# A two-layer graph network on one core: the gating's maximum by lane beside all expert units, its sums in PSUM, and thirteen tiles of expert rows fetched early

## The chip, the cores and the metric

One core of a Trainium2 chip runs the whole program. The metric is the device time of one execution in microseconds (us). The kernel before took 5134.38 us (median of three runs, 5131.2 to 5140.59). The profiled execution is a run of its own; its times are in the section on the profile.

## The reference, cut to what matters

3125 nodes carry 256 features. The program computes two layers. Layer 0: a weighted sum over 53125 edges and a linear attention, then a mixture of four experts whose gate is itself a small graph attention. Layer 1: a linear map per relation (six), a sum over the 53125 edges by relation, an attention over the six relations, another linear attention, and a mixture of eight experts. What changes lies in layer 0's gate and between it and layer 1's edge sum:

```python
h = (x_flat @ W_gat).reshape(M, HEADS, NUM_EXPERTS)           # 3125 x 4 heads x 4
a_src, a_dst = (h * att_src).sum(-1), (h * att_dst).sum(-1)
e = leaky_relu(a_src[src] + a_dst[dst], 0.2)                  # 32768 edges and 3125 loops
e_max = segment_max(e, dst)
ee = exp(e - e_max[dst])
denom = segment_sum(ee, dst)
agg = segment_sum(h[src] * (ee / denom[dst])[:, :, None], dst) + b_gat
scores = layernorm(agg, ln_gamma, ln_beta).reshape(M, HEADS, NUM_EXPERTS).mean(1)
topk_s, topk_i = top_k(scores, 2); w = softmax(topk_s)
for ei in range(4):                                           # every expert for every node
    out += where(topk_i == ei, w, 0).sum(-1)[..., None] * (gelu(x @ W1[ei] + b1[ei]) @ W2[ei] + b2[ei])
```

## The kernel before, in words

The nodes stand as 25 tiles of 125 rows. Edge lists are sorted into tables beforehand: each table has tiles of 128 edges, one edge per partition ("lane"), and all edges of a tile go to nodes of one node tile. `tab[:, t, 0]` is the source row of each lane's edge, `tab[:, t, 1]` its place in the node tile, and `tb[0, t]` the number of the node tile, read into registers by `tile_numbers` (line 473), four at a time. The gate's table `by_key` has 288 tiles; the table of layer 1's edges, `by_rel`, has 576.

The program is a row of blocks, one per phase, each with a queue of instructions for every engine, and a barrier of all engines at its end. Where a block has a job for GpSimd, that engine scatters edge records of `by_rel` into a table in DRAM, one indirect DMA per column of 128 records (line 222, 416 columns in all). `scatter` ends by waiting until its columns have landed, so a block lasts at least as long as its job. The phases that the change touches, in order:

- `layer_norm_stats` of the gate (line 106): statistics of 25 tiles on VectorE while SyncE's queue loads W_gat and the weights of the four experts. No job.
- `project` (730): normalises, transposes and multiplies 25 tiles by W_gat. Job: columns 0 to 88.
- a block of `gating` (lines 1566 to 1595): a_src, a_dst, the rows to be sent (h, a_src, and a_src split into three bf16 parts) and their store to DRAM. No job.
- `gat_max` (1140): for each group of four edge tiles GpSimd gathers rows of 32 values; ScalarE casts the parts, TensorE turns them so that edges lie along the free axis (line 1243) and spreads each head's row over 125 partitions (1250, 1255); VectorE makes a penalty for edges of other nodes (1290), takes the maximum along 128 edges in one custom instruction per tile and head (1313) and folds it into `top` at a register's address (1297). Beside each group runs one expert unit, that is one expert on one node tile: hidden layer (1096), gelu on ScalarE (1114), output (1106), bias on VectorE (1121), store by SyncE. The 72 groups hold 72 of the 100 units.
- a short block for the node's own edge (1598 to 1622).
- `gat_spread` (1337): gives each edge the a_dst and the maximum of its node: a one-hot in bf16 on VectorE (1373), turned by TensorE (1423), copied out as f32 by ScalarE (1400), and multiplied in f32 with the eight values of the node tile at a register's address (1436). The last 28 units run here. Job: 88 to 240.
- `gat_weights` (1456): exp and weighted rows.
- `gat_sum` (1480): an f32 one-hot (1503) times 20 values per edge in f32 (1538) gives per-tile sums in PSUM, and VectorE adds each to `part` at a register's address (1514). Job: 240 to 376.
- a block that makes the gates, then `experts0_sum` (1695): five loads bring the 12.8 MB of expert outputs back from DRAM, VectorE adds 100 weighted pieces to x (1720). Job: 376 to 416.
- statistics and `project` of layer 1; a block that stores x and loads Wm (2731 to 2741), `fold_context` (893), a block that clears `sT` and reloads the table of `by_rel` (2750 to 2762), `mix_weights` (1724), and then layer 1's edge sum.

The loops of `gat_max`, `gat_spread` and `gat_sum` are hardware loops over 18 rounds of four groups. The order in each queue is the order of the source.

## Time and profile before

| | |
|---|---|
| median of three runs | 5134.38 us |
| the profiled execution, whole | 5123.54 us |
| its span, first to last instruction | 5121.8 us |
| TensorE matmuls, busy | 3502.9 us (68%), 18856 |
| VectorE, busy | 2531.1 us (49%) |
| GpSimd, busy | 2135.5 us (42%) |
| ScalarE, busy | 938.4 us (18%) |
| mean granted TensorE clock | 0.802 of full speed |

The span is read by stretches: each phase is a stretch of its own, and in each another engine or the DMA is the last to finish. A busy time is that of the whole stretch; "granted clock" is the share of TensorE's full 2.4 GHz, 0.50 being its lower level of 1.2 GHz. Time in which an engine's queue reads registers or computes addresses is not counted as busy; the profile shows it as "issue" in front of the instruction.

### The profile page before, as it was taken

The numbers are of one execution on the slowest core, as the hardware profiler recorded it, in microseconds if no ns is written. First come the engines' busy times: TensorE is split into PE (matmuls) and PEld (weight loads), VectorE is DVE, ScalarE is ACT, GpSimd is POOL, SyncE is SP. The second block draws the span as 40 slices with busy tenths as digits, with TensorE's granted clock in tenths as the row PEclk, the third lists the DMA queues.
The fourth block names the chain that finished last, engine by engine and source line by source line (L and its number), as shares of the span: only waits on it lengthen the run. The fifth ranks groups of instructions, "written<-read, shape, count | busy, mean of one in ns | idle before, by whom it ended". The sixth has DMA issues, their size and how long they took to land. (4 is left out here: it accounts for less than half of the span.)

```text
span 5121.8 us, 75735 instructions
## 1 busy us (share of the span) xinstructions
PE 3502.9 (68%) x18856; PEld 2747.4 (54%) x18857; DVE 2531.1 (49%) x9477; ACT 938.4 (18%) x2192; POOL 2135.5 (42%) x2227
## 2 busy tenths in 40 slices
PE   1855536666358888965097477777769999559595
PEld 0542324444346667965044366666657767359484
DVE  4367947887246774455443456666543333141101
ACT  0300000000123333300011011111113333116242
POOL 2766757776555555654300466666530000000202
PEclk7977778887579999755599678787779999779797
DMA  1100023334111120000233233333960000230112
GB/s 50 26 2 4 2 78 101 106 106 89 38 22 29 29 27 23 13 1 1 118 94 104 79 93 98 92 99 94 87 60 5 5 6 5 83 117 0 41 33 68
DMA packets 198746, 272.29 MB, mean 53 GB/s; under 512 B 75442, under 2 KB 159522, under 8 KB 197112
## 3 DMA queue, kind: packets, MB, share of 16 engines
q0 software_dynamic: 91392, 146.81, 14.3%
q1 hardware_dynamic: 107241, 124.28, 7.7%
q8 instruction: 33, 0.54, 0.0%
q14 instruction: 80, 0.66, 0.0%
HBM read 204.90 MB, written 65.97 MB: 53 GB/s over the span
## 5 line engine op out<-in xcount | busy, mean ns | idle before, releaser
L1793 POOL DMA_INDIRECT r_gath<-transformed,tab_c x576 | 548.3, 952 | 391.8 <-PE r_prod L1934 236.3
L222 POOL DMA_INDIRECT table_wc<-wc_rec,wc_addr x416 | 405.7, 975 | 333.8 <-issue 125.6
L1934 PE MATMUL r_prod<-r_hot,r_gath 128*128 128x125 f32 x2304 | 408.6, 340 | 188.1 <-DVE r_hot L1846 144.4
L222 POOL DMA_INDIRECT table_ka<-ka_rec,ka_addr x416 | 404.4, 972 | 247.7 <-issue 125.3
L529 POOL DMA_INDIRECT ag_gath<-support,ka_tab x448 | 425.5, 950 | 178.1 <-issue 135.5
L1934 PEld LDWEIGHTS r_prod<-r_hot,r_gath 128*128 128x128 f32 x2304 | 375.4, 249 | 220.1 <-DVEq L1861 134.8
L2507 POOL DMA_INDIRECT by_expert<-f_nodes,f_pos x25 | 29.5, 1179 | 952.2 <-DVE f_pos L2482 944.9
L1855 DVE TENSOR_TENSOR r_sT<-r_sT,r_prod 128x250 f32 x576 | 239.4, 416 | 344.3 <-issue 158.9
L681 PE MATMUL ag_prod<-ag_gath,ag_hot 128*125 128x256 f32 x896 | 278.7, 466 | 183.0 <-DMA ag_gath<-support,ka_tab 179.9
L1192 POOL DMA_INDIRECT bm_gath<-gat_rows,kb_tab x288 | 271.7, 943 | 197.7 <-ACT b_ge L1209 127.9
L681 PEld LDWEIGHTS ag_prod<-ag_gath,ag_hot 128*125 128x125 f32 x896 | 192.2, 224 | 258.8 <-DMA ag_gath<-support,ka_tab 221.1
L1313 DVE CUSTOM_DVE_ANT_0 bm_junk<-bm_wide,bm_pen 125x128 bf16<-125x128 f32 x1152 | 265.1, 286 | 92.6 <-PE bm_wide L1255 91.5
L2058 PE MATMUL r_pqk<-r_sc_T,r_w 128*128 128x375 f32 x800 | 261.9, 485 | 18.0 <-ACT r_sc_T L2127 17.9
L554 DVE TENSOR_TENSOR x<-x,ag_prod 125x256 f32 x448 | 188.1, 420 | 98.0 <-PE ag_prod L681 66.2
L154 ACT ACT_TABLE_LOAD x4 | 5.1, 1283 | 1188.8 <-PEq L64 1188.8
L2339 PE MATMUL f_hid<-f_rT,f_w 128*128 128x128 f32 (+1 forms) x1824 | 218.8, 279 | 1.9 <-ACT f_rT L2365 1.9
L2339 PEld LDWEIGHTS f_hid<-f_rT,f_w 128*128 128x128 f32 x1824 | 214.2, 195 | 4.4 <-ACT f_rT L2365 2.8
L2058 PEld LDWEIGHTS r_pqk<-r_sc_T,r_w 128*128 128x128 f32 x800 | 151.0, 191 | 114.8 <-ACT r_sc_T L2127 18.1
L1106 PE MATMUL bm_y<-b_w,bm_hT 128*125 128x256 f32 x576 | 169.5, 445 | 33.5 <-ACT bm_hT L1114 26.5
L1538 PE MATMUL bs_pa<-b_ge,bs_hot 128*125 x576 | 133.2, 378 | 85.5 <-DVEq L1517 69.0
L544 DVE TENSOR_SCALAR ag_hot<-ramp,ka_tab 128x125 f32<-128x125 f32 x448 | 162.0, 363 | 36.4 <-PEq L64 36.4
L878 PE MATMUL c_po<-c_w,c_xTc 128*125 128x512 f32 x400 | 177.6, 597 | 1.1 <-ACT c_xTc L815 1.1
(563 smaller groups left out, 7111.1 us busy)
## 6 DMA issues: line engine op xcount, KB each, us to landing
transformed<-c_tr SPq DMA_DIRECT2D x75, 250.0 KB
e_y<-expert_out SPq DMA_DIRECT2D x5, 2500.0 KB
r_gath<-transformed,tab_c POOLq DMA_INDIRECT x576, 2.8
expert_out<-bm_ys SPq DMA_DIRECT2D x72, 125.0 KB
f_wd<-in_L_ffn_Wd_dram SPq DMA_DIRECT2D x8, 1024.0 KB
ag_gath<-support,ka_tab POOLq DMA_INDIRECT x448
table_ka<-ka_rec,ka_addr POOLq DMA_INDIRECT x416, 2.1
table_wc<-wc_rec,wc_addr POOLq DMA_INDIRECT x416, 2.1
```

Of the source, the lines that this page charges most:

```text
L222: nc.gpsimd.indirect_dma_start(self.table, bass.IndirectOffsetOnAxis(ap=self.addr[:, c:c + 1], axis=0), self.rec[:, c, :], None).then_inc( ...
L529: nc.gpsimd.indirect_dma_start(gath[:, b, t % G, :], None, source, bass.IndirectOffsetOnAxis(ap=tab[:, t, 0:1], axis=0)).then_inc(gathered ...
L554: nc.vector.tensor_tensor(a, a, prod[k % 2][j // 2][0:P, j % 2, :], ALU.add).then_inc(summed, 1)
L681: ins = nc.tensor.matmul(prod[k % 2][j // 2][0:P, j % 2, :], hot[:, g, j, :], gath[:, g, j, :], start=True, stop=True)
L878: ins = nc.tensor.matmul(bank(s, b)[:, 0:n], xTc[:, s, k, :], w_sb[:, k, 512 * b:512 * b + n], start=(k == 0), stop=(k == KC - 1))
L1192: nc.gpsimd.indirect_dma_start(gath[:, b, t % G, :], None, source, bass.IndirectOffsetOnAxis(ap=tab[:, t, 0:1], axis=0)).then_inc(gathered ...
L1313: ins = nc.vector.tensor_tensor_reduce(junk[:, c, j, :], wide[c][:, e], pen[:, s, e], 1.0, FAR, ALU.add, ALU.max, best[:, s, c, j:j + 1])
L1793: nc.gpsimd.indirect_dma_start(gath[:, b, t % G, :], None, source, bass.IndirectOffsetOnAxis(ap=tab[:, t, 0:1], axis=0)).then_inc(gathered ...
L1855: nc.vector.tensor_tensor(a, a, prod[g % 2][:, j, :], ALU.add).then_inc(summed, 1)
L1934: ins = nc.tensor.matmul(prod[g % 2][:, j, h * P:(h + 1) * P], gath[:, b, j, h * 128:(h + 1) * 128], hot[:, b, j, :], start=True, stop=True)
L2058: ins = nc.tensor.matmul(pqk[i % 2][:, :], w[:, k, c * 128:(c + 1) * 128], sc_T[:, s, k, 3 * P * hh:3 * P * (hh + 1)], start=(k == 0), sto ...
L2339: ins = nc.tensor.matmul(self.hid[s][m // 4][:, m % 4, :], self.w1[:, k, m * 128:(m + 1) * 128], self.rT[:, k, :], start=(k == 0), stop=(k ...
```

## The change

- The rows sent hold 20 values and no bf16 parts. `gat_max` keeps, for every node tile and head, an array `acc` of 128 lanes by 125 nodes. ScalarE makes a tile's penalty by lane (Square of 2^55 times the distance between node number and the lane's own place: zero at the lane's node, huge elsewhere), and VectorE does per tile and head one `scalar_tensor_tensor`: penalty minus the lane's a_src, minimum with `acc` at a register's address, in place. After the last tile TensorE turns the 25 x 4 arrays and VectorE reduces them. All 100 expert units run beside it, spread evenly over the 288 tiles, each buffer of theirs doubled. No loops are left.
- `gat_spread` has no units; the eight values per node go as three bf16 parts, so that its second matmul is bf16 with 24 columns, and VectorE sums the three parts. Numbers of the next group are read ahead.
- `gat_sum` splits the 20 values into three bf16 parts (ScalarE and VectorE in turn, in nine pieces of 32 tiles), and adds all tiles by matmul into one PSUM tensor at a register's address.
- SyncE loads the expert rows of node tiles 0 to 12 from `gat_spread` on; `experts0_sum` loads the other twelve in three parts.
- The job's columns: 0 to 16 in the statistics, 16 to 88 in `project`, 88 to 104 in the block behind it, 104 to 184 in `gat_spread`, 184 to 248 in `gat_sum`, 248 to 280 in `experts0_sum`, 280 to 416 in layer 1's `project`.
- x is stored and Wm loaded behind the weights of layer 1's statistics; `fold_context` waits for them. The clearing of `sT`, the reload and `mix_weights` are one block.

```diff
@@ gat_max, scalar
+            for t in range(T):
+                if t >= NP:
+                    act.wait_ge(least, H * (t - NP + 1))
+                nc.scalar.activation(pen[:, t % NP, :], cn["ramp"][:, 0:P], ACT.Square, bias=away[:, t:t + 1], scale=AWAY
+                                     ).then_inc(pen_made, 1)
+                for n in gelu_at.get(t, ()):
+                    ffn.gelu(act, n)
@@ gat_max, tensor
+            ffn.hidden(pe, 0)
+            for n in range(ffn.count):
+                if n + 1 < ffn.count:
+                    ffn.hidden(pe, n + 1)
+                ffn.output(pe, n)
+            pe.wait_ge(all_least, 1)
+            for b in range(NT):
+                if b >= 4:
+                    pe.wait_ge(reduced, b - 3)
+                for h in range(H):
+                    ins = nc.tensor.matmul(turn[b % 4][:, h, :], acc[:, b, h, :], cn["ident"][:, :], start=True, stop=True)
@@ gat_max, vector
+            nc.vector.memset(acc[:, :, :, :], 1.0e38).then_inc(cleared, 1)
+            for k in range(groups):
+                numbers = ahead
+                if k + 1 < groups:
+                    ahead = numbers_of(k + 1)
+                dve.wait_ge(gathered[k % NG], 16 * G * (k // NG + 1))
+                for j in range(G):
+                    t = k * G + j
+                    dve.wait_ge(pen_made, t + 1)
+                    for h in range(H):
+                        a = acc[:, bass.ds(numbers[j], 1), h, :].rearrange("p a f -> p (a f)")
+                        if t:
+                            dve.wait_ge(least, H * (t - 1) + h + 1)
+                        nc.vector.scalar_tensor_tensor(a, pen[:, t % NP, :], ge[:, t, 16 + h:17 + h], a, ALU.subtract, ALU.min
+                                                       ).then_inc(least, 1)
+                    for n in keep_at.get(t, ()):
+                        ffn.keep(dve, n)
...
@@ gat_spread, tensor
+                for j in range(G):
+                    ins = nc.tensor.matmul(px[k % NG][:, j, :, :].rearrange("p c i -> p (c i)"), hotT[:, k % NG, j, :],
+                                           adm[:, bass.ds(numbers[j], 1), :, :].rearrange("p a c i -> p (a c i)"),
+                                           start=True, stop=True)
@@ gat_sum, tensor
-                        ins = nc.tensor.matmul(pa[g][:, j, :], hot[:, g, j, :], 
-                                               ge[:, bass.ds(r * step + g * G + j, 1), :].rearrange("p a f -> p (a f)"), start=True, stop=True)
+                    ins = nc.tensor.matmul(total[:, bass.ds(numbers[j], 1), 0:60].rearrange("p a f -> p (a f)"), hot[:, k % NG, j, :],
+                                           gt[:, t, :, :].rearrange("p i f -> p (i f)"), start=False, stop=False)
@@ experts0_sum
+            dve.wait_ge(headed, 16)
+            add(head, 0, 0, first, 0)
+            for g in range(parts):
+                dve.wait_ge(loaded[g], 16)
+                add(tail, first, first + g * G, first + (g + 1) * G, (first + g * G) * N_EXP0)
@@ layer 1
-                            sp.dma_start(rows(x_in_d), x[:, :, :]).then_inc(kept_x, 16)
-                            sp.dma_start(wm[:, :, :], chunks(A["L1_mix_Wm"])).then_inc(kept_x, 16)
-                            sp.wait_ge(kept_x, 32)
+                                     moves=[(wm[:, :, :], chunks(A["L1_mix_Wm"])), (rows(x_in_d), x[:, :, :])],
+                                     moved=moved)
+                            pool_job=lambda pool: by_rel.scatter(pool, 280, by_rel.cols))
```

## Rows read from the trace of the kernel before

**Rows 1.** By stretch: length, busy PE, PEld, DVE, ACT, POOL, clock, DMA, GB/s.
```profile
1283.00:1307.00 24.00, 0.00 (x0) 0.00 (x0) 13.28 (x54) 1.51 (x2) 0.00 (x0) 0.50 0.66 199
1307.00:1427.00 120.00, 46.75 (x200) 44.16 (x200) 15.34 (x50) 16.24 (x50) 84.33 (x88) 0.50 0.02 1
1427.00:1443.00 16.00, 0.00 (x0) 0.00 (x0) 5.42 (x16) 0.00 (x0) 0.00 (x0) 0.50 0.21 25
1443.00:1951.00 508.00, 428.15 (x2376) 315.48 (x2376) 351.42 (x2736) 187.42 (x610) 274.49 (x303) 0.92 0.17 28
1956.00:2199.00 243.00, 232.58 (x1536) 222.39 (x1536) 88.14 (x388) 90.13 (x198) 147.90 (x152) 0.79 0.07 16
2211.00:2427.00 216.00, 133.17 (x576) 125.97 (x576) 118.33 (x581) 0.03 (x1) 133.85 (x136) 0.50 0.02 1
2443.00:2551.00 108.00, 0.00 (x0) 0.00 (x0) 41.40 (x100) 0.00 (x0) 39.60 (x40) 0.50 0.29 119
2796.00:2831.00 35.00, 2.08 (x4) 1.17 (x4) 2.15 (x9) 0.00 (x0) 0.00 (x0) 0.50 0.28 99
2831.00:2869.00 38.00, 3.58 (x16) 3.49 (x16) 18.51 (x4) 0.00 (x0) 13.85 (x1) 0.50 0.21 71
```

**Rows 2.** Groups of instructions in `gat_max`: busy, mean ns, idle before and its releaser.
```profile
L1313 DVE CUSTOM_DVE_ANT_0 bm_junk<-bm_wide,bm_pen 125x128 bf16<-125x128 f32 x1152 | 265.1, 286 | 92.6 <-PE bm_wide L1255 91.5
L1214 ACT ACT_TABLE_LOAD x17 | 21.8, 1283 | 63.0 <-PE bm_vt L1243 63.0
```

**Rows 3.** Timeline of TensorE in `gat_max`, one unit: start, duration, instruction.
```profile
1555.02 1.99 PE L1106 MATMUL bm_y<-b_w,bm_hT 128*125 128x256 f32 x8
1556.85 1.95 PE L1096 MATMUL bm_hid<-xT,b_w 128*128 x16
```

**Rows 4.** Timeline of VectorE and GpSimd in `experts0_sum`.
```profile
2484.41 8.41 DVE L1720 SCALAR_TENSOR_TENSOR x<-e_y,gates,x 125x256 f32<-125x256 f32 x20 [10.98 <-DMA e_y<-expert_out]
2504.64 8.38 DVE L1720 SCALAR_TENSOR_TENSOR x<-e_y,gates,x 125x256 f32<-125x256 f32 x20 [11.82 <-DMA e_y<-expert_out]
2487.81 1.24 POOL L222 DMA_INDIRECT table_wc<-wc_rec,wc_addr  x1 [0.30 <-issue]
```

**Rows 5.** VectorE in `gat_sum`: two timeline rows, then its queue's own operations, min/median/max ns.
```profile
2300.39 0.17 DVE L1514 TENSOR_TENSOR bs_part<-bs_part,bs_pa 125x20 f32 x1 [0.17 <-issue]
2301.18 0.87 DVE L1503 TENSOR_SCALAR bs_hot<-ramp,kb_tab 128x125 f32<-128x125 f32 x4 [0.29 <-DVE bs_part L1514]
L1514 DVEq ALU_OP  x288: 43/43/47, 2217.4 to 2422.4; - x144
L476 DVEq TENSOR_LOAD <-kb_tb x144: 339/343/357, 1467.4 to 2420.6; - x144
```

**Rows 6.** Timeline of VectorE at the end of layer 0's edge sum.
```profile
1274.83 0.42 DVE L554 TENSOR_TENSOR x<-x,ag_prod 125x256 f32 x1 [0.33 <-DVE x L554]
```

**Rows 7.** TensorE's queue in layer 1's experts: eight matmuls use each number.
```profile
L2530 PEldq FUSED_REGOPS  x256: 46/46/46, 4810.3 to 5060.8; - x128
L2530 PEldq ALU_OP  x32: 34/38/38, 4810.1 to 5059.2; - x32
```

**Rows 8.** TensorE in `gat_spread`: a late group's f32 matmuls, its queue's address step.
```profile
2143.11 1.82 PE L1436 MATMUL bx_px<-b_adm,bx_hotT 125*128 x8
2145.25 1.82 PE L1436 MATMUL bx_px<-b_adm,bx_hotT 125*128 x8
L1436 PEldq ALU_OP  x288: 34/34/38, 1963.2 to 2196.2; - x144
```

**Rows 9.** The job's last column in `project`, and VectorE's first instruction behind it.
```profile
1417.30 0.96 POOL L222 DMA_INDIRECT table_wc<-wc_rec,wc_addr  x1 [0.30 <-issue]
1427.88 0.58 DVE L1575 TENSOR_TENSOR b_t<-b_h,b_att_s 125x400 f32<-125x400 f32 x1 [49.18 <-PEq L64]
```

**Rows 10.** The block that stores x, SyncE's queue; then the clearing of `sT`.
```profile
2796.75 22.91 SPq L2735 DMA_DIRECT2D m_wm<-in_L_mix_Wm_dram  x1
2836.14 17.56 DVE L2758 MEMSET r_sT<- 128x21000 f32 x1 [6.43 <-issue]
```

More of the change, by code:

```diff
@@ L1322, in _ @@
-            penalty(0, 0)
-            group(0, 0, first=True)
-            for g in range(1, NG):
-                group(0, g)
-            with dve.Fori(1, rounds - 1) as r:
-                for g in range(NG):
-                    group(r, g)
-            for g in range(NG):
-                group(rounds - 1, g, last=(g == NG - 1))
-            numbers = tile_numbers(nc, "vector", so.tb, so.tiles - G, G)
-            dve.wait_ge(freed[H - 1], rounds * NG + 1)
-            for j in range(G):
-                larger(rounds * NG, (NG - 1) % 2, numbers, j)
@@ L1350, in gat_spread @@
     tabf = so.tab[:, :, :].bitcast(F32)
-    step = NG * G
-    rounds = so.tiles // step
-    left = NT - rounds
+    groups = so.tiles // G
     with nc.Block() as block:
@@ L1403, in _ @@
-            act.sem_inc(ffn.y_made, 1)
-            with act.Fori(0, left) as r:
-                one_round(r, True)
-            with act.Fori(left, rounds) as r:
-                one_round(r, False)
+            for k in range(groups):
+                act.wait_ge(turned, k + 1)
+                if k >= NG:
+                    act.wait_ge(spread_out, k - NG + 1)
+                nc.scalar.activation(hotT[:, k % NG, :, :], pt[k % NG][:, :, :], ACT.Copy).then_inc(hotT_ready, 1)
         @block.tensor
@@ L1543, in gating @@
+            for i in range(4):
+                ins = nc.tensor.matmul(total[:, 8 * i:8 * i + 8, :].rearrange("p t f -> p (t f)"), none[:, 0:P], none[:, :],
+                                       start=False, stop=True)
+            ins.then_inc(finished, 1)
 def gating(nc, cn, A, x, xT, gates, hs_d, y_d, so, pool_jobs):
```

639 lines of the change are left out of this document (259 added, 380 removed).

## The prediction

> **What bounds the kernel now.** I read the busy time by stretch first [rows 1], because the phases are fenced by barriers and each has its own last engine; the page's shares are an average over them. The chain of waits of the page only reaches back over the last 45 us and says nothing here. Then I read the groups and timelines inside the stretches that change.
>
> In [rows 1] the reader is to see who is full. The gate's statistics (1283 to 1307) have VectorE busy 13 of 24 us and DMA at 199 GB/s: the weight loads end them. `project` (120 us) has no engine full, but GpSimd's 88 columns fill it: the last starts at 1417.30 and VectorE goes on at 1427.88 [rows 9]. So a column takes 0.96 + 0.30 = 1.26 us, and behind the last there are 9.6 us until its landing and the barrier are through. `gat_max` is 508 us with TensorE 428 busy, VectorE 351: they hand work to each other, and neither is full. `gat_spread` has TensorE 233 of 243; late in it, at half clock, a group comes every 2.13 us [rows 8]. `gat_sum` is 216 us with nobody above 134; VectorE's queue and waits between the two engines pace it. `experts0_sum` (108 us) is the loading of 12.8 MB: VectorE stands 10.5 to 12 us before each of its packs of 20 [rows 4]. The store of x fills the next 35 us, its second transfer's issue alone being held for 22.91 us [rows 10].
>
> **The part before `gat_max`.** Sixteen columns in the statistics need 16 x 1.26 + 9.6 = 29.8 us against 24: +6. `project` keeps 72: 72 x 1.26 + 9.6 = 100 against 120: -20 (the tiles themselves end at some 72 us, cover enough). Sixteen columns in the next block need 29.8 against 16: +14. That it sends fewer values and drops ten small VectorE operations is hidden by them. Sum 0.
>
> **`gat_max`, 508 us before.** Gone are the turning, the spreading of rows, the penalty in PSUM, 1152 custom instructions (265 us [rows 2]) and 288 small folds. New:
>
> - TensorE has 100 units and nothing else until the end. A unit's output takes 1.83 us start to start, its hidden layer 1.95 [rows 3]: 3.78 us at full clock, 378 for all, and some 6 for a start at half clock: 384.
> - GpSimd's 288 gathers at 1.25 to 1.26 us: 363, and some 6 for the first landing: 369. GpSimd no longer waits for ScalarE to empty a buffer, as the rows go straight to their place.
> - VectorE's data side: the instruction of the same kind with 256 columns comes every 0.42 us [rows 4]. A width of 20 costs 0.17 and one of 256 0.42 [rows 5, 6], that is 1.04 ns a column, so 125 columns take 0.42 - 0.14 = 0.28. Four per tile and a third of a unit's bias add give 1.28 us.
> - VectorE's queue: an in-place instruction at a register's address starts every 0.17 + 0.17 = 0.34 us though it is busy for half of that [rows 5]; the rest is its address. Four heads share one number, and [rows 7] show that the multiplication (`ALU_OP`) is then done once per number and the rest per instruction: 32 against 256. Without its 43 ns and the gap behind it a further head costs about 0.265. Per tile 4 x 0.265 + 0.08, and a quarter of a read of four numbers (0.34 + 0.1): 1.25 us. Waits on instructions four back should be met already.
> - So 1.3 us per tile, 374 us, behind a clearing of `acc`: 12500 columns at 17.56 us per 21000 [rows 10] are 10.4, so 385. ScalarE is far from full (187 us busy before [rows 1]).
>
> Three engines end within 4% of each other (385, 384, 369) and are tied by windows of eight tiles and two buffers; I add 15 for that: 400. Then a tail with nobody beside it: 25 x 4 arrays turned in f32, eight passes each 0.122 us (1.95 / 16): 0.98 per tile, 25 us, 3 for the first ones at half clock, 4 for the last reduction, the fold and the barrier. Together 432: **-76**. Bounds: if all waits vanish 421; if every address and wait costs as the first head's, and reads are not hidden (1.7 us a tile), 11 + 490 + 32 = 533.
>
> One thing no row has: Square. Copy and Gelu alternate in each of the four groups of a round, and there are 17 loads in front of Copy for 18 rounds [rows 2], so the two share a table and a load comes with the loop only. Square is taken as the same: 0. If it is not, 200 loads of 1.283 us are 257 us more on ScalarE, some 440 us in all: the stretch would be some 470. The Trainium skill (ScalarE: Activation LUTs, "Table sets: the hidden batching unit") says that cheap functions are in every set as filler; by that the loads are none, and for Copy the trace agrees.
>
> **The block behind it.** Three bf16 parts of 200 values, five chained small operations, partly beside the exp: +2.
>
> **`gat_spread`, 243 us before.** GpSimd: 80 x 1.26 + 9.6 = 110. TensorE's queue: recorded steps per matmul are 98 ns of address (the `ALU_OP` of 34 [rows 8] with two more); VectorE's queue shows that four steps with 158 ns recorded take 0.34, near 47 ns extra per step [rows 5]. Four matmuls then take 4 x 0.24, the numbers 0.47, the four turning ones 0.2: 1.63 us a group, 117 for 72. VectorE: 288 one-hots at 0.22, four in 0.87 [rows 5], and 72 reductions: 85. Filled and emptied: 120, **-123**. Bounds: 110 (GpSimd alone) and 72 x 2.13 = 153, if a group comes no sooner than before. I take the queue's count, because the f32 passes that filled 1.82 of the 2.13 are gone. The loading of 13 tiles (6.7 MB, some 52 us) lies beside this; in `experts0_sum` GpSimd's columns ran beside such loads at the usual pace (39.6 us busy for 40 [rows 1]).
>
> **`gat_sum`, 216 before.** GpSimd: 64 x 1.26 + 9.6 = 90. TensorE's queue without turning: 1.43 x 72 = 103, 5 for the first parts, 3 for three additions: 111. VectorE: 288 one-hots (63), 18 subtractions (14): 77. So 111, **-105**; bounds 91 and 130.
>
> **`experts0_sum`, 108 before.** 12.8 MB took 99.6 us to the last pack's start, so 6.14 MB take 48; 16 additions at 0.42 and a barrier 8: 56, **-52**. Beside it 52 additions of loaded tiles (22 us) and 32 columns (40 + 9.6 = 50), both covered, the latter by little.
>
> **Layer 1.** The store of x now goes ahead of `project`'s own stores in SyncE's queue. It held the next issue for 22.91 us [rows 10], while the first store comes some 10 us into `project`, and its buffer is wanted two tiles later: +6 (0 to 20). 136 columns there (171 + 9.6 = 181) lie within 228 us, cover enough. The block of the store falls from 35 to the folding's 6: **-29**. Clearing, reload and `mix_weights` in one: 38 falls to 5 + 17.56 + 2 = 25, **-13**, as the loads of 2.2 MB fit beside the clearing. Two more barriers: +2.
>
> **Sum.** 0 - 76 + 2 - 123 - 105 - 52 + 6 - 29 - 13 + 2 = -388. Against the profiled execution's 5123.5 this gives 4735.5. The median of the runs lies 10.9 above that execution, so I predict **4746**.
>
> **The rivals.**
>
> 1. *The columns and gathers pace everything.* TensorE's queue runs further ahead than counted: `gat_spread` 110, `gat_sum` 91, `gat_max` 421. For it: reads are now a group ahead. Against: the register steps stay. 4746 - 10 - 20 - 11 = 4705.
> 2. *The maximum gains nothing.* VectorE's queue needs 1.7 us a tile (the waits are instructions too, four more per tile): 533, so 4746 + 101 = 4847. For it: [rows 5] show a queue, not the data, as the limit. Against: [rows 7]. The table loads above would end at 4784.
> 3. *VectorE and GpSimd shut each other out.* 1152 instructions with two SBUF operands (326 us and 42 of bias adds) and 303 GpSimd instructions (274 us [rows 1]) in series: 642 + 43 = 685, so 4999. Against it stand [rows 4]: 20 such instructions took 8.41 us with GpSimd busy and 8.38 with GpSimd done; GpSimd's one took 1.24 in place of 0.96. That is the rule of the Trainium skill (SBUF — State Buffer, "SBUF: two separate sides"): the shared port pair is an exclusive lock, also for a VectorE instruction with two SBUF inputs. By that rule it would be this 4999; the trace of such a pair does not show it.
> 4. *Slower than before.* At layer 0's edge sum an instruction at a register's address started 0.33 us after the end of the one it waited for [rows 6]. If the waits on `least` bite, each of the 1152 costs 0.28 + 0.33 = 0.61: 703, with number reads 32 and bias adds 42, 11 ahead and a tail at half clock of 51: 839, so 4746 + 407 = 5153. It decides from about 0.60 us per instruction. Against: there each waited for the instruction just before, here for the fourth back, which has ended by then.
>
> **How the numbers follow.** The forecast has 0.67, rival 1 0.10, rival 2 0.17, rival 3 0.02, rival 4 0.03; 0.01 is left for early rows that are not there in time (52 lost, 4798). The forecast's own range is 4700 to 4800. The range reaches to rivals 1 and 2: 4660 to 4860. A difference of 0.2% (10 us) is what a measurement can tell: faster 0.96, same 0.01, slower 0.03.
>
> **What would show it.** `gat_max` near 432 with VectorE above 85% busy and 1.3 us per tile, then 25 to 31 us of turning; no table loads between Square and Gelu; `gat_spread` near 120 and `gat_sum` near 111 with TensorE's queue last, GpSimd done before; the first tail part of the expert rows landing while VectorE still adds loaded tiles; the block of the store gone. It would be wrong with tiles above 1.6 us, TensorE at half clock within `gat_max`, or a standstill of `project` behind the store of x.

## The result, and the profile after

The changed kernel takes 4784.55 us (median of four runs, 4781.12 to 4790.54) against 5135.32 (four runs, 5131.2 to 5140.59): 0.932 of the time before, with a 95% interval of 0.9308 to 0.9331. The forecast was 4746, with a range of its own of 4700 to 4800. The profiled execution after has a span of 4788.8 us (before 5121.8), so the two profiles differ by 333.0; the medians differ by 350.8.

The busy time of the changed kernel by stretch (length, busy PE, PEld, DVE, ACT, POOL with counts, granted clock, DMA share, GB/s), in the order of [rows 1]:

```profile
1285.00:1312.00 27.00, 0.00 (x0) 0.00 (x0) 13.13 (x54) 1.51 (x2) 15.43 (x16) 0.50 0.58 177
1312.00:1411.00 99.00, 46.75 (x200) 44.18 (x200) 15.34 (x50) 16.24 (x50) 69.26 (x72) 0.50 0.02 1
1411.00:1436.00 25.00, 0.10 (x1) 0.13 (x1) 3.32 (x7) 0.00 (x0) 15.37 (x16) 0.50 0.20 11
1436.00:1849.00 413.00, 369.73 (x2400) 337.67 (x2400) 363.81 (x1252) 198.17 (x689) 282.88 (x288) 0.97 0.25 40
1849.00:1876.00 27.00, 24.59 (x200) 24.40 (x200) 18.23 (x29) 0.00 (x0) 0.00 (x0) 0.89 0.00 1
1882.00:2019.00 137.00, 100.64 (x576) 65.93 (x576) 75.63 (x361) 43.00 (x72) 77.57 (x80) 0.50 0.14 51
2031.00:2157.00 126.00, 89.99 (x296) 53.22 (x296) 78.68 (x311) 19.00 (x27) 64.30 (x64) 0.50 0.02 2
2172.00:2230.00 58.00, 0.00 (x0) 0.00 (x0) 41.19 (x101) 0.00 (x0) 37.37 (x32) 0.50 0.27 107
2247.00:2488.00 241.00, 218.39 (x712) 115.44 (x712) 91.94 (x177) 40.60 (x87) 130.80 (x136) 0.96 0.37 106
2494.00:2518.00 24.00, 3.58 (x16) 3.49 (x16) 18.36 (x4) 0.00 (x0) 13.80 (x1) 0.50 0.36 112
2518.00:3465.00 947.00, 672.16 (x3804) 613.51 (x3804) 551.39 (x1626) 121.13 (x249) 549.49 (x576) 0.75 0.44 90
```

The reader is to see three things. `gat_max` is now the fourth and fifth row: TensorE 370 and VectorE 364 busy of 413 at nearly full clock, then 27 us of turning. `gat_spread` and `gat_sum` (137 and 126) have TensorE 101 and 90 busy, and nobody else above 79: no engine fills either stretch. And the last row, layer 1's edge sum, is a stretch whose code nobody touched; before, its row was this:

```profile
2869.00:3802.00 933.00, 661.85 (x3804) 604.47 (x3804) 548.74 (x1627) 121.07 (x249) 548.26 (x576) 0.77 0.46 91
```

Stretch by stretch, as changes in us:

| stretch | predicted | measured |
|---|---|---|
| statistics, project, block behind it (with one barrier ahead) | 0 | -7 |
| `gat_max` | -76 | -68 (508 to 440) |
| block behind it | +2 | 0 |
| `gat_spread` | -123 | -105 (243 to 138) |
| `gat_sum` | -105 | -90 (216 to 126) |
| `experts0_sum` | -52 | -50 |
| layer 1's `project` | +6 | +12 (228.4 to 240.3) |
| block of the store | -29 | -29 |
| clearing, reload, `mix_weights` | -13 | -14 |
| more barriers | +2 | 0 |
| layer 1's edge sum | 0 | +14 |
| all behind it | 0 | +4 |
| sum | -388 | -333 |

The groups of VectorE in `gat_max` (busy, mean ns of one, idle before and its releasers), and ScalarE's single table load:

```profile
L1234 DVE SCALAR_TENSOR_TENSOR bm_acc<-bm_pen,b_ge,bm_acc 128x125 bf16 x1152 | 325.3, 345 | 44.0 <-DVE bm_acc L1234 15.1 <-ACT bm_pen L1194 11.7 <-issue 8.6
L1139 DVE TENSOR_TENSOR bm_ys<-bm_y,bu_f_b 125x256 f32<-125x256 f32 x100 | 41.6, 416 | 2.6 <-DMA expert_out<-bm_ys 2.5
L1130 ACT ACT_TABLE_LOAD x1 | 1.3, 1283 | 0.0
```

### The profile page after: what moved, and what is told of

It is laid out like the page before. It is cut to its first block and busy times, and to the rows that moved or that the text cites. A ratio compares the mean times of both kernels' runs of the same rounds, so it can differ in the third digit from the quotient of the medians.

```text
span 4788.8 us, 70744 instructions
## 1 busy us (share of the span) xinstructions
PE 3315.9 (69%) x17840; PEld 2584.3 (54%) x17841; DVE 2511.3 (52%) x7717; ACT 920.5 (19%) x2171; POOL 2152.3 (45%) x2212
## 3 DMA queue, kind: packets, MB, share of 16 engines
q14 instruction: 126, 1.03, 0.1%
## 5 line engine op out<-in xcount | busy, mean ns | idle before, releaser
L1234 DVE SCALAR_TENSOR_TENSOR bm_acc<-bm_pen,b_ge,bm_acc 128x125 bf16 x1152 | 325.3, 345 | 44.0 <-DVE bm_acc L1234 15.1
L1185 POOL DMA_INDIRECT b_ge<-gat_rows,kb_tab x288 | 282.9, 982 | 91.7 <-issue 87.5
L1110 PE MATMUL bm_hid<-xT,bu_w 128*128 128x125 f32 x1600 | 197.7, 278 | 52.4 <-PEq L64 52.4
L1110 PEld LDWEIGHTS bm_hid<-xT,bu_w 128*128 128x128 f32 x1600 | 197.6, 195 | 57.9 <-issue 52.5
L1120 PE MATMUL bm_y<-bu_w,bm_hT 128*125 128x256 f32 x800 | 195.5, 388 | 34.5 <-DVE bm_ys L1139 34.2
```

The costliest lines, as they stand in the source:

```text
L1110: ins = self.nc.tensor.matmul(self.hid[n % 2][:, m, :], self.w1[:, e, k, m * 128:(m + 1) * 128], self.xT[:, k, t, :], start=(k == 0), stop ...
L1120: ins = self.nc.tensor.matmul(self.y[n % 2][:, 0:D], self.hT[:, n % 2, m, :], self.w2[:, n % N_EXP0, m, :], start=(m == 0), stop=(m == sel ...
L1185: nc.gpsimd.indirect_dma_start(ge[:, t, :], None, source, bass.IndirectOffsetOnAxis(ap=tab[:, t, 0:1], axis=0)).then_inc(gathered[g], 16)
L1234: nc.vector.scalar_tensor_tensor(a, pen[:, t % NP, :], ge[:, t, 16 + h:17 + h], a, ALU.subtract, ALU.min).then_inc(least, 1)
```

## The experiments

All stretches are read from one profiled execution of each kernel; where a total stands without a range, it is of one run. The two kernels with constants and the one without units leave part of the calculation out or send sums to wrong tiles; they serve for times only.

**What paces `gat_spread` and `gat_sum`.**

```diff
             def numbers_of(k):
-                return tile_numbers(nc, "tensor", so.tb, k * G, G)
+                return [(k * G + j) * NT // so.tiles for j in range(G)]
...
-                                           adm[:, bass.ds(numbers[j], 1), :, :].rearrange("p a c i -> p (a c i)"),
+                                           adm[:, numbers[j], :, :].rearrange("p c i -> p (c i)"),
```

> In gat_spread and gat_sum the number of the node tile is a constant in place of a register that is read from the table; the reads and address steps of TensorE's queue are gone, the matmuls stay (so the sums go to wrong tiles). Theory A, the queue paces both: in the changed kernel a group of gat_spread takes 1.9 us, of which 4 x 0.19 are recorded as issue before a weight load and 0.38 as issue behind the turning. Without them TensorE needs about 1.1 us a group, VectorE 0.87 + 0.26 = 1.13, and GpSimd's 80 columns 110 us become the end: gat_spread 137.7 falls to 110 to 113. gat_sum falls from 125.6 to 90 to 95 (64 columns: 90; 72 groups of VectorE at 1.1: 80). Rival B, the half clock's matmuls and hand-overs between the engines pace it: gat_spread stays above 130 and gat_sum above 118. Layer 1's edge sum, whose code is untouched, took 947.7 against 933.3 in the kernel before; if where its granted clock's pattern falls decides that, it may come out anywhere from 930 to 950; if the placement of tensors in DRAM decides it, it stays at 947 to 948.

The reductions of `gat_spread`, one per group (duration min/median/max, first and last start), in the changed kernel and with constants:

```profile
L1283 DVE TENSOR_REDUCE b_xp<-bx_px x72: 257/258/259, 1886.6 to 2018.7; 128x32 f32<-128x96 f32 x72
```

```profile
L1283 DVE TENSOR_REDUCE b_xp<-bx_px x72: 236/254/259, 1884.6 to 1953.8; 128x32 f32<-128x96 f32 x72
```

A group falls from 1.86 to 0.97 us: half of the changed kernel's group is the register read and the four addresses. With that gone TensorE is through after 72 us, and GpSimd's 80 columns end the stretch at 1996 (114 us). `gat_sum` came to 99 and not 92: GpSimd's 64 columns end it, and there one of them lasts up to 1.74 us (0.96 in the middle; the lengthened ones end some 0.84 us after a VectorE subtraction with two SBUF inputs, see `gat_max` below). The whole took 4738.06 us in one run. So theory A holds, with `gat_sum` 4 us above its range.

The columns were taken out of both stretches instead:

```diff
-                   [lambda pool: by_rel.scatter(pool, 16, 88), lambda pool: by_rel.scatter(pool, 104, 184),
-                    lambda pool: by_rel.scatter(pool, 184, 248),
+                   [lambda pool: by_rel.scatter(pool, 16, 88), lambda pool: None,
+                    lambda pool: None,
...
-                            pool_job=lambda pool: by_rel.scatter(pool, 280, by_rel.cols))
+                            pool_job=lambda pool: by_rel.scatter(pool, 136, by_rel.cols))
```

> GpSimd has no columns in gat_spread, gat_sum; 32 stay in experts0_sum, all others (280) go to layer 1's project. Theory A, TensorE's queue paces the two stretches: gat_spread stays within 2 us of 137.7 and gat_sum within 2 us of 125.6. Rival B, GpSimd's transfers hold them up, by port or by DMA: they fall by more than 5 us each. project of layer 1 has 280 columns at 1.26 + 9.6 = 362 us in place of 240, so the whole is some 120 us slower than the changed kernel.

The reductions ran from 1888.0 to 2020.0, the matmuls of `gat_sum` from 2037.6 to 2153.3: 132.0 and 115.7, where the changed kernel has 132.1 and 115.8. GpSimd's transfers cost these stretches nothing. The whole took 4910.94.

Turning matmuls between the others:

```diff
+                if k + 2 < groups:
+                    may_turn(k + 2)
...
                 for j in range(G):
                     ins = nc.tensor.matmul(px[k % NG][:, j, :, :]...
+                    if k + 2 < groups:
+                        turn_one(k + 2, j)
```

> In gat_spread the four turning matmuls of group k+2 are issued between the four address-register matmuls of group k, in place of all four ahead of them. Theory, TensorE's queue works out an address while the array loads and multiplies what was issued before: in the changed kernel the turning (0.50 us a group) stands by itself and each of the other four waits 0.19 for its address. Mixed, a pair takes 0.10 + 0.19 and a group 4 x 0.295 + 0.38 = 1.56 in place of 1.9: gat_spread falls from 137.7 to 114 to 122. Rival: the address steps start only when the instruction before them is through; then a group stays at 1.9 and the stretch within 3 us of 137.7.

The weight loads of one group, first of the changed kernel, then of this one:

```profile
1951.67 0.50 PEld L1300 LDWEIGHTS bx_pt<-bx_ident_b,bx_hot 128*125 128x125 bf16 x4
1952.55 0.10 PEld L1318 LDWEIGHTS bx_px<-b_adm,bx_hotT 125*128 125x128 bf16 x1 [0.38 <-issue]
1952.85 0.10 PEld L1318 LDWEIGHTS bx_px<-b_adm,bx_hotT 125*128 125x128 bf16 x1 [0.19 <-issue]
1953.14 0.10 PEld L1318 LDWEIGHTS bx_px<-b_adm,bx_hotT 125*128 125x128 bf16 x1 [0.19 <-issue]
1953.44 0.10 PEld L1318 LDWEIGHTS bx_px<-b_adm,bx_hotT 125*128 125x128 bf16 x1 [0.19 <-issue]
```

```profile
1952.33 0.10 PEld L1325 LDWEIGHTS bx_px<-b_adm,bx_hotT 125*128 125x128 bf16 x1 [0.84 <-issue]
1952.34 0.20 PEld L1301 LDWEIGHTS bx_pt<-bx_ident_b,bx_hot 128*125 128x125 bf16 x1
...
1953.23 0.20 PEld L1301 LDWEIGHTS bx_pt<-bx_ident_b,bx_hot 128*125 128x125 bf16 x1
1954.18 0.10 PEld L1325 LDWEIGHTS bx_px<-b_adm,bx_hotT 125*128 125x128 bf16 x1 [0.76 <-issue]
```

The theory was half right. A pair takes the 0.29 us that the address matmul had taken alone, so turning is free there. But the read of the next numbers had stood behind the turning's 0.50 us, and is now bare: 0.76 to 0.84 us of issue between groups. A group went from 1.86 to 1.83 us (1889.1 to 2019.3 for 71), the whole to 4786.37. What counts is the sum over the queue, and both orders have the same.

**What paces `gat_max`.**

```diff
-            ffn.hidden(pe, 0)
-            for n in range(ffn.count):
...
-                for n in gelu_at.get(t, ()):
-                    ffn.gelu(act, n)
...
-                    for n in keep_at.get(t, ()):
-                        ffn.keep(dve, n)
```

> gat_max without the hundred expert units (TensorE, their gelu and their bias on VectorE are left out; SyncE stores rows of x in place of their rows, so the transfers stay). The changed kernel's 1152 instructions on acc took 399 us, 1.385 a tile, of which the bias adds are 0.145. Theory A, VectorE's stream of work paces the stretch: 1.24 a tile would be 357, and then the gathers at 1.25 to 1.28 end it: 362 to 370 from the first to the last of the 1152. Rival B, each instruction's address and its wait cost 0.345 whatever stands beside: 395 to 400. Rival C, TensorE's units paced it: with 384 for the units gone it is the gathers, as in A, but then the variant with fixed addresses stays at 399.

395 us (4786.98 in all), rival B's number, but it has to be read by stretch (columns as above): the rows of x that I had SyncE store in place of the units' are sent all at once, and as long as they run VectorE is slower.

```profile
1520.00:1560.00 40.00, 0.00 (x0) 0.00 (x0) 30.15 (x106) 10.39 (x26) 30.25 (x33) 0.50 0.39 109
1560.00:1600.00 40.00, 0.00 (x0) 0.00 (x0) 34.44 (x122) 12.02 (x31) 30.55 (x32) 0.50 0.12 9
```

From 1560 to 1800 it has 727 instructions on `acc` in 240 us: 0.33 each, 1.32 a tile. In the changed kernel (928 from 1480 to 1800, beside 83 bias adds) it is 0.345, 1.38 a tile. So a tile without any unit takes 1.32, still above the gathers' 1.25 (32 in 40 us), and the units' bias adds cost only some 0.06 of their 0.145: the stream on `acc` itself paces the stretch.

```diff
-                return tile_numbers(nc, "vector", so.tb, k * G, G)
+                return [(k * G + j) * NT // so.tiles for j in range(G)]
...
-                        a = acc[:, bass.ds(numbers[j], 1), h, :].rearrange("p a f -> p (a f)")
+                        a = acc[:, numbers[j], h, :]
```

> gat_max with a constant for the number of the node tile in place of a register's address on VectorE (the minimum goes to wrong tiles; units, gathers, penalties and waits stay). Theory A, the data side of VectorE (0.28 an instruction, 1.27 a tile with the bias adds) and not its queue paces the stretch; register reads show as 15 us of idle time: 370 to 385 us for the 1152 in place of 399, TensorE's units (384) or the gathers last. Rival B, the address steps are hidden and something else paces it: within 3 us of 399. Rival C, all of the queue is address: VectorE falls to the gathers' 1.26, and the units' 384 end it.

None of the three: 464 us, 65 slower than with registers (4842.27 in all). The timeline of this kernel (start us, length, engine, line, operation), VectorE's and GpSimd's rows:

```profile
1606.08 3.19 DVE L1234 SCALAR_TENSOR_TENSOR bm_acc<-bm_pen,b_ge,bm_acc 128x125 f32<-128x125 bf16 x12
1607.17 2.91 POOL L1185 DMA_INDIRECT b_ge<-gat_rows,kb_tab  x1 [0.30 <-issue]
1609.19 0.41 DVE L1139 TENSOR_TENSOR bm_ys<-bm_y,bu_f_b 125x256 f32<-125x256 f32 x1
```

and its lines of the gathers and of VectorE's instructions (duration ns min/median/max, first and last start):

```profile
L1185 POOL DMA_INDIRECT b_ge<-gat_rows,kb_tab x288: 940/992/5662, 1437.3 to 1905.9; - x144
L1234 DVE SCALAR_TENSOR_TENSOR bm_acc<-bm_pen,b_ge,bm_acc x1152: 329/344/416, 1450.1 to 1914.5; 128x125 f32<-128x125 bf16 x192
```

The same of the changed kernel, a run of twelve with a gather inside it, and the two lines:

```profile
1510.63 3.48 DVE L1234 SCALAR_TENSOR_TENSOR bm_acc<-bm_pen,b_ge,bm_acc 128x125 bf16 x12 [0.22 <-issue]
1512.19 1.04 POOL L1185 DMA_INDIRECT b_ge<-gat_rows,kb_tab  x1 [0.30 <-issue]
```

```profile
L1185 POOL DMA_INDIRECT b_ge<-gat_rows,kb_tab x288: 943/948/1077, 1436.5 to 1806.0; - x144
L1234 DVE SCALAR_TENSOR_TENSOR bm_acc<-bm_pen,b_ge,bm_acc x1152: 331/343/420, 1450.4 to 1849.3; 128x125 bf16 x192
```

Twelve instructions take 3.19 us with constants and 3.38 to 3.48 with registers. Each lasts 0.34 and overlaps the next, so without the address VectorE starts one about every 0.26 us in place of 0.28. Beside such runs a gather of GpSimd lasts 2.91, in one case 5.66 us, where none lasts over 1.08 with registers. The mean from 1480 to 1880 is 1.33; in the changed kernel, from 1480 to 1800, it is 0.98. VectorE then stands 127.5 us waiting for gathered rows.

The ends of the long gathers show when they are let go. The one above ends at 1610.08, 0.48 us after the bias add (1609.19 + 0.41) that follows the run, and the bias add reads one operand from PSUM. The other long ones are alike: each of the 60 gathers over 1.5 us ends 0.80 to 0.83 us after the last instruction of a run on `acc` has ended. This is the mechanism of rival 3, on a kernel that I had not thought of. Why it leaves the changed kernel alone is not shown. Both kernels have unbroken runs of twelve, and only with constants are gathers held in them; what differs inside such a run is the 0.02 us between two starts. That this is enough stays an inference, as no run varied it by itself. Nor is every gather beside such a run held: one at 1614.14 took 1.03. And since VectorE waited for rows here, no run shows what it would take with constants and free gathers.

The Trainium skill (SBUF — State Buffer, "SBUF: two separate sides") says that a VectorE instruction with two SBUF inputs, against a GpSimd instruction that reads SBUF, holds the shared port pair for its whole length. The gathers read their row numbers from SBUF, and the kernel with constants agrees in that something holds them until the run is over (2.91 and 5.66 us). In the changed kernel the same 1152 instructions lengthen a gather by at most 0.13 us.

**The store of x, the columns and the early load.**

```diff
-                                     moves=[(wm[:, :, :], chunks(A["L1_mix_Wm"])), (rows(x_in_d), x[:, :, :])],
+                                     moves=[(wm[:, :, :], chunks(A["L1_mix_Wm"]))],
...
+                with nc.Block() as block:
+                    @block.sync
+                    def _(sp):
+                        sp.dma_start(rows(x_in_d), x[:, :, :]).then_inc(moved, 16)
+                        sp.wait_ge(moved, 32)
```

> The store of x goes back into a block of its own behind layer 1's project, as in the kernel before (Wm is still loaded ahead). Theory, its issue holds SyncE's queue for 17.6 us and this alone is the cause of project's 12 us: project falls from 240.3 to 228 to 230, the store's block takes 23 to 29, and the whole is 12 to 17 us slower than the changed kernel. Rival, the 136 columns beside project cause its 12 us (DMA or port): it stays at 238 to 241 and the whole is 25 to 29 slower.

Two later kernels put the store in other places: tile by tile among `project`'s own stores (a part of the five-edit kernel below, which has 168 columns there and not 136), and as one transfer from GpSimd's queue behind its last column:

```diff
+                    def rest_and_x(pool):
+                        by_rel.scatter(pool, 280, by_rel.cols)
+                        pool.dma_start(rows(x_in_d), x[:, :, :]).then_inc(kept_x, 16)
+                        pool.wait_ge(kept_x, 16)
```

> The five-edit kernel took 4730, not 4688: its store of x tile by tile made layer 1's project longer (241.4 us from the first to the last matmul on kvp; 234.5 in the changed kernel, 225.3 with the store alone behind it), VectorE waiting 98 us for stored buffers. Here GpSimd issues the store as one transfer behind its last column of project, on its own queue, and waits for it; eight columns more go to the gate's project, sixteen to gat_spread, eight to gat_sum, so that 136 stay in project and end some 40 us before it. Theory, what hurts project is the store standing in SyncE's queue ahead of or between the stores it waits for: kvp's matmuls span 225 to 228, the other stretches as in the five-edit kernel, the whole 4730 - 15 = 4715 (4705 to 4722). Rival, the bytes hurt wherever they are issued (3.2 MB beside 22 MB): 232 or more, the whole 4725 or more.

| store of x | from the first to the last matmul on kvp, us |
|---|---|
| own block, no columns (the kernel before) | 222.1 |
| own block, 136 columns | 225.3 |
| ahead of `project`'s stores (the changed kernel) | 234.5 |
| tile by tile | 241.4 |
| from GpSimd's queue, at 177 us of the stretch | 251.5 |

SyncE's queue in the changed kernel (start, length), and then what VectorE waited for (total us, times, longest) there, in the tile-by-tile kernel and in the one with GpSimd's queue:

```profile
2251.97 17.62 SPq L836 DMA_DIRECT2D xT_kept<-xT  x1
```

```profile
DVE c_low L791 <- DMA transformed<-c_tr: 10.2, 1, 10.2
```

```profile
DVE c_low L791 <- DMA transformed<-c_tr: 98.0, 18, 7.9
```

```profile
DVE c_low L791 <- DMA transformed<-c_tr: 33.3, 2, 20.8
```

kvp is the tensor in which `project` sums over all its tiles, so these matmuls span it. The columns cost 3 us, so the first theory of the store held against the columns. The second fell: SyncE's queue alone is not what hurts. Issued from GpSimd's queue, the 3.2 MB held the stretch up most (26 us), with one wait of 20.8 for buffers that `project` stores. Beside stores that already move 100 GB/s from two buffers, the cost goes by when the bytes are sent, and is least at the start. The kernel without expert units shows how much the moment counts. Its code here is the changed kernel's, but its statistics last longer, so that the store is issued 19.1 us ahead of `project`'s first matmul on kvp (2234.1 and 2253.2) and not 15.1 (2232.5 and 2247.6). SyncE's issue is then held 11.05 us in place of 17.62, and the matmuls span 225.0 us in place of 234.5, as with no store at all. The kernel with the store alone took 4805.31; from the last matmul on kvp to the clearing of sT it has 40 us (2473.3 to 2513.2), the changed kernel 12 (2482.1 to 2494.0), so the store by itself costs 28. The GpSimd one took 4747.93 (ratio 0.9247, 0.9234 to 0.926).

```diff
-        HEAD = 13
+        HEAD = 1
```

> Only one tile of expert rows is loaded early (HEAD 1 in place of 13); experts0_sum loads the other 24 in six parts of four. Theory, the load is the bound of experts0_sum and costs nothing beside gat_spread: experts0_sum grows from 58 to 102 to 108 (12.3 MB at the 6.14 MB per 48 us seen, and the last part's additions), gat_spread stays within 2 us of 137.7. Rival, the early load slowed gat_spread: it falls by 5 or more.

4826.08. `project` began 47.6 us later (2295.2 for 2247.6), and the reductions of `gat_spread` took 132.1 us, as before the edit. The early load is worth 48 us in these stretches and costs `gat_spread` nothing (the whole is 42 slower, as layer 1's edge sum took 8 less in this kernel).

**The edge sum's 14 us.**

```diff
-        support_d, hs_d, trans_d = dram("support", [N, D]), dram("gat_rows", [N, 20]), dram("transformed", [N_REL * N, D])
+        support_d, hs_d, _, trans_d = dram("support", [N, D]), dram("gat_rows", [N, 20]), dram("between", [N, 12]), dram("transformed", [N_REL * N, D])
```

> A DRAM tensor of 3125 x 12 values, used by nothing, stands behind the sent rows, so that all later DRAM tensors (the transformed rows that layer 1's edge sum gathers among them) lie where they lay in the kernel before. All else is the changed kernel. Theory A, the edge sum's 14 us come from where its granted clock's pattern falls against its tiles: it stays at 916 to 919 from the first to the last addition to sT (901 in the kernel before), the granted clock of the stretch at 0.765. Rival B, the placement decides it: 900 to 903.

```diff
+                with nc.Block() as block:
+                    @block.sync
+                    def _(sp):
+                        sp.dma_start(by_rel.tab[:, :, :], by_rel.rows).then_inc(reloaded, 16)
...
+                    @block.vector
+                    def _(dve):
+                        nc.vector.memset(sT[:, 0:half, :], 0.0)
```

> The clearing of sT with the reload, and mix_weights, are two blocks again, as in the kernel before; the rest is the changed kernel. Step of the prediction: the merged block saves 13 us (24 against 37.5). Theory A on the 14 us of layer 1's edge sum: the merged entrance (what runs and loads just ahead of it) sets where its tiles start against the clock's pattern; then the edge sum comes back to 900 to 903 from 916. Rival B: not the entrance; 908 to 919 as in eight of eight variants of the changed kernel.

> The kernel before, unchanged, a second profiled execution. Its edge sum of layer 1 took 901.4 us from the first to the last addition in the one profile there is; eight variants of the changed kernel took 908 to 919. Theory A, that is a property of the kernel before: 900 to 904 again. Rival B, it is chance from execution to execution: it may be 908 to 919 here.

The additions to sT, in the kernel before and in the changed kernel:

```profile
L1855 DVE TENSOR_TENSOR r_sT<-r_sT,r_prod x576: 415/416/418, 2897.8 to 3799.2; 128x250 f32 x192
```

```profile
L1768 DVE TENSOR_TENSOR r_sT<-r_sT,r_prod x576: 415/416/418, 2546.6 to 3462.9; 128x250 f32 x192
```

From the first to the last they take 901.4 and, in the second execution of the kernel before, 901.7; 916.3 after, 916.2 with padded rows, 910.5 with the entrance undone. The other variants fall into two bands: 915.8 to 919.1 (constants in the sums, interleaved turning, no columns, no units, store alone, store from GpSimd's queue) and 908.1 to 909.2 (constants in `gat_max`, one tile early, the five edits below). The placement is not the cause. The totals were 4789.36 padded, 4789.3 with the entrance undone, 5128.54 for the kernel before.

One reciprocal of 1.72 us stands in each of the 25 node tiles, so its starts time the tiles. Two in a row, the 21st and then the whole line, first before, then after:

```profile
3090.80 1.72 DVE L1886 RECIPROCAL r_rr<-r_rr 128x250 f32<-128x250 f32 x1
3126.70 1.72 DVE L1886 RECIPROCAL r_rr<-r_rr 128x250 f32<-128x250 f32 x1
3606.73 1.72 DVE L1886 RECIPROCAL r_rr<-r_rr 128x250 f32<-128x250 f32 x1
L1886 DVE RECIPROCAL r_rr<-r_rr x25: 1715/1717/1718, 2876.3 to 3768.1; 128x250 f32<-128x250 f32 x25
```

```profile
2777.09 1.72 DVE L1799 RECIPROCAL r_rr<-r_rr 128x250 f32<-128x250 f32 x1
2814.61 1.72 DVE L1799 RECIPROCAL r_rr<-r_rr 128x250 f32<-128x250 f32 x1
3265.14 1.72 DVE L1799 RECIPROCAL r_rr<-r_rr 128x250 f32<-128x250 f32 x1
L1799 DVE RECIPROCAL r_rr<-r_rr x25: 1716/1717/1718, 2525.3 to 3431.7; 128x250 f32<-128x250 f32 x25
```

The 14.6 us fall into two parts. Up to the 21st tile it is 730.4 us before and 739.8 after. In the changed kernel the tiles settle at 37.54 us and stay there; in the kernel before they climb to 37.5 as well, but three times one of 35.9 comes in between, and the climb starts again. The granted clock goes with it. Rows of 150 us, one with a short tile from before, one from after:

```profile
3061.00:3211.00 150.00, 105.01 (x628) 96.05 (x627) 92.10 (x274) 19.58 (x40) 93.26 (x99) 0.80 0.34 96
```

```profile
2710.00:2860.00 150.00, 107.70 (x625) 98.95 (x624) 90.38 (x268) 19.59 (x40) 91.50 (x96) 0.77 0.33 94
```

The other part is the last four tiles: 161.4 us before, 166.6 after. The DMA engines are 95% and 87% busy there, where they were at a third, and the gathers land late (about 9 us after their issue in place of 2.8). The granted clock is 0.71 and 0.70, so the clock does not tell them apart.

| kernel | up to the 21st tile | tiles of 35.9 | last four tiles |
|---|---|---|---|
| before, two executions | 730.4, 732.5 | 3, 2 | 161.4, 161.9 |
| constants in `gat_max`; one tile early | 731.5; 726.7 | 3; 4 | 167.6; 170.3 |
| entrance undone; five edits | 741.9; 738.8 | 0 | 161.8; 162.0 |
| changed kernel and the seven other variants | 739.5 to 741.3 | 0 | 166.6 to 168.0 |

So the band of 908 to 911 holds two kinds of kernel. With the entrance undone the tiles settle at 37.54 as in the changed kernel: the entrance has no part in the first 9 us, and theory A is wrong on them. Its 6 us lie in the last four tiles. The kernel with the entrance undone, the one with five edits and the second execution of the kernel before ran on one chip and have the short end; the other variants ran on two other chips and have the long one. The chip of the two main profiles is not on record, and no kernel is known to have run on both kinds, so whether the chip or the kernel makes that difference stays open. Of the first 9 us it is shown that they come with the higher granted clock of the short tiles; no run set the clock by itself, and what brings a short tile or keeps it away stays open. The Trainium skill (TensorE: Matmul & The Clock Gate, "Part 1: The HAM clock gate (the "warmup" mystery)") calls the number of slow matmuls at a start variable from run to run; here two executions of one kernel agree to 0.3 us in the whole, and differ by 2.1 up to the 21st tile.

The entrance itself: from the clearing's start to the edge sum's first matmul it is 26.1 us in the changed kernel (2494.0 to 2520.1) and 40.2 with the entrance undone (2489.4 to 2529.6). The merged block is worth 14.

**A faster version.**

```diff
-                   [lambda pool: by_rel.scatter(pool, 16, 88), lambda pool: by_rel.scatter(pool, 104, 184),
-                    lambda pool: by_rel.scatter(pool, 184, 248),
-                    lambda pool: by_rel.scatter(pool, 0, 16), lambda pool: by_rel.scatter(pool, 88, 104),
-                    lambda pool: by_rel.scatter(pool, 248, 280)])
+                   [lambda pool: by_rel.scatter(pool, 0, 40), lambda pool: by_rel.scatter(pool, 80, 152),
+                    lambda pool: by_rel.scatter(pool, 152, 224),
+                    lambda pool: None, lambda pool: None,
+                    lambda pool: by_rel.scatter(pool, 224, 248), lambda pool: by_rel.scatter(pool, 40, 80)])
...
-                return tile_numbers(nc, "tensor", so.tb, k * G, G)
+                return tile_numbers(nc, "tensor", so.tb, k * G, 2 * G)
...
-        HEAD = 13
+        HEAD = 15
```

> Five edits on the changed kernel. (1) In gat_spread and gat_sum TensorE's queue reads the numbers of two groups at once, and in gat_spread turning matmuls stand between the address-register ones. Interleaving alone showed four pairs at 0.29 us and then 0.76 to 0.84 us of issue in which a number read stands: a read therefore costs the queue about 0.76 and not the 0.34 recorded. Halved, a group of gat_spread takes 4 x 0.295 + 0.4 = 1.55 (118 us in place of 137.7), of gat_sum 1.35 (108 in place of 125.6). Rival: the cost of a read grows with its numbers; both stay within 3 us. (2) No columns in the gate's statistics and the block behind project: 24 and 15.3 in place of 27 and 24.5. (3) 40 columns in the gate's project instead of 72: 75 in place of 99.7; 40 columns after the last gather of gat_max, hidden behind the end of VectorE and the turning: 440 stays. (4) The store of x goes tile by tile among project's stores: 228 to 231 in place of 240.3. (5) Fifteen tiles of expert rows early, the other ten in parts of two: experts0_sum 44 to 48 in place of 58. Sum: -20 -17 -3 -9 -25 -11 -12 = -97, so 4688 (4670 to 4710).

4730.28 us (4727.71 to 4738.59), 0.9231 of the kernel before (0.9216 to 0.9247): faster than both kernels, by less than I expected (4688). Its rows for the gate's `project`, `gat_spread`, `gat_sum` and `experts0_sum`:

```profile
1306.00:1383.00 77.00, 46.71 (x200) 44.16 (x200) 15.29 (x50) 16.25 (x50) 38.35 (x40) 0.50 0.02 4
1841.00:1972.00 131.00, 95.30 (x576) 60.49 (x576) 75.93 (x362) 43.05 (x72) 69.51 (x72) 0.50 0.16 61
1984.00:2104.00 120.00, 89.91 (x296) 53.24 (x296) 78.61 (x310) 18.85 (x27) 72.54 (x72) 0.50 0.02 2
2120.00:2167.00 47.00, 0.00 (x0) 0.00 (x0) 41.78 (x101) 0.00 (x0) 35.42 (x24) 0.50 0.28 110
```

and the register reads of TensorE's queue in `gat_spread` and `gat_sum`, of this kernel and of the changed one:

```profile
L478 PEldq TENSOR_LOAD <-kb_tb x72: 587/591/799, 1843.2 to 2095.3; - x72
```

```profile
L478 PEldq TENSOR_LOAD <-kb_tb x144: 327/330/528, 1884.0 to 2149.3; - x144
```

The columns gave what was expected (the first gather at 1398.4 for 1436.5: 38 us), and so did the early load (11). The numbers did not: a read of eight lasts 0.591 where one of four lasts 0.330, so that `gat_spread` fell by 7 and `gat_sum` by 6, the rival's case more than mine. The store by tile added 7.

## Why the prediction was right or wrong

- *What bounded each stretch* held: the loads in `experts0_sum`, the columns in the gate's `project` and the short blocks, TensorE's queue in the two stretches with one-hots. Table loads between Square and Gelu: none, there is one in the whole stretch, so Square at the price of Copy was right.
- *Before `gat_max`*, 0 forecast, -7: sixteen columns made the short blocks 27 and 25, below the 29.8 each. The 9.6 us behind the last column were taken from a row of the kernel before and were too many in those two.
- *`gat_max`*, 432 forecast, 440. The 1152 instructions took 399 us; the forecast had 374 for them and 15 for three engines tied together. The term missed is VectorE's queue: 0.265 for a further head was what an instruction takes with no register at all (0.26 with constants); with one it is 0.28 in a run and 0.33 with number reads and waits. "Three engines end within 4%" was wrong in so far as TensorE and GpSimd did not matter: without any unit a tile still took 1.32, and the gathers were through 43 us before VectorE (the last starts at 1806.0). Beginning: 13 us for the clearing and the wait ahead of it in place of 10.4. The tail was 26 and not 32.
- *`gat_spread`*, 120 forecast, 138, and *`gat_sum`*, 111 forecast, 126: 33 of the 55 us. The step that failed is the 0.24 us per address matmul, reckoned as 98 ns recorded and 47 extra for each step. It is 0.295 in both stretches, though the weight load in it is 0.10 in one and 0.18 in the other. Four of them per group make 0.22 us more, 16 us over 72 groups. In `gat_spread` the turning adds what is left. The kernel with constants shows that this queue was what held both stretches above their columns; the bounds (153 and 130) held.
- *`project` of layer 1*: the mechanism occurred (17.62 us of a held issue, then a wait of 10.2 for a buffer), but the price was 12, inside the bound of 20 and twice the value taken. Nine of the 12 are the store's and three are the columns', which the forecast had as covered.
- *Store's block, merged block, `experts0_sum`*: -29, -14 and -50, each within 2 us.
- *The edge sum*, 0 forecast, +14, and +4 behind it. No step of the prediction looked at stretches whose code stays. Nine of the 14 come with the clock, five lie in the last four tiles, where the DMA is nearly full; neither cause is settled.
- *The median.* I took the median to lie 10.9 above the profiled execution, as before. After, it lies 6 below (4784.55 against 4790.54). That hid 17 of the 55 us: the forecast was 39 off by the medians, 55 by the profiles.
- *Rivals.* 1 and 2 did not occur. 3 did not occur in the changed kernel and did in the one with constants; its small chance had a poor reason. I judged it by a row of 20 instructions spaced 0.42 apart with a GpSimd instruction in them [rows 4], not by how tightly the new ones would stand. 4 did not: the instruction four back had mostly ended. VectorE stood 15.1 us in all for its own instructions, in 40 places.

## What to carry to other kernels

Count an engine's queue by what it shows from start to start in a loop of the same kind, not by recorded steps plus a guess: 0.295 us for a matmul at a register's address, 0.28 to 0.33 for a VectorE instruction at one, 0.3 for four numbers read. GpSimd's columns cost least beside work that leaves GpSimd idle at its end: moved out of two short blocks and behind the last gather of `gat_max`, they gave back 16 us and `gat_max` did not grow. A large transfer beside a stretch that stores from two buffers is not free, and its price goes by the moment: send it early, and measure.

## What the runs showed of the hardware

- Taking work out of VectorE's queue made the kernel 58 us slower (4842.27 for 4784.55). With 0.26 us from start to start, in runs of instructions with two SBUF inputs, GpSimd's gathers were held until the run was over (up to 5.66 us for one); with 0.28 they were not (1.08 at most).
- The time of an untouched stretch of 900 us moved by up to 2% (901 to 919) between variants that differ only ahead of it. Two things add up: whether its tiles stay at 37.54 us or a tile of 35.9 comes in between, with a higher granted clock (some 9 us), and whether its last four tiles take 162 or 167 us.
- 3.2 MB sent at once beside a stretch that moves 100 GB/s cost it nothing, 9 or 26 us, by when they were sent, and 16 in 25 pieces; alone they cost 28.
